# Scan phase of a language-model tower: channel convolution on TensorE, norm statistics two blocks ahead, other step schedule

**Profiler page.** The page is one execution under the profiler, slowest core; times in us unless marked ns, Lnnn a source line. Parts: engine busy times, 40 slices in busy tenths (PEclk is TensorE's granted clock), DMA queues, the critical chain, the costliest instruction groups (busy, mean ns, idle before and its releaser), DMA issues. The chain is left out here.

```text
span 3512.1 us, 45024 instructions
## 1 busy us (share of the span) xinstructions
PE 2845.4 (81%) x12060; PEld 1612.5 (46%) x12061; DVE 2009.4 (57%) x3188; ACT 1398.5 (40%) x2445; POOL 1997.7 (57%) x1133
## 2 busy tenths in 40 slices
PE   4679999847877887787878787878766669999998
PEld 3557777611222221222212221222125669999998
DVE  2212332249789878888898888888847721111111
ACT  1212222235555555455545454455423323333332
POOL 5401111137788877887779777877857733333333
PEclk8869999958888888888888888888875589999999
DMA  4300000023213321223213221222213367776675
GB/s 118 94 14 14 13 13 13 10 78 111 94 49 102 102 92 62 98 90 102 84 66 102 93 99 48 98 95 81 76 50 109 103 159 162 162 162 163 163 164 117
DMA packets 182580, 318.20 MB, mean 91 GB/s; under 512 B 29828, under 2 KB 84765, under 8 KB 182278
## 3 DMA queue, kind: packets, MB, share of 16 engines
q1 hardware_dynamic: 153734, 285.28, 26.8%
q0 software_dynamic: 28800, 32.40, 5.0%
HBM read 245.60 MB, written 59.48 MB: 87 GB/s over the span
## 5 line engine op out<-in xcount | busy, mean ns | idle before, releaser
L778 POOL TENSOR_TENSOR arena<-arena 128x1024 f32<-128x1024 f32 x336 | 787.0, 2355 | 150.5 <-PE ps L1260 150.5
L1879 DVE TENSOR_TENSOR_SCAN ps<-ps,arena 128x1024 f32<-128x1024 f32 x288 | 658.5, 2286 | 222.7 <-ACT ps L1464 210.7
L1260 PE MATMUL ps<-arena,fold 128*32 128x512 f32 x1536 | 465.3, 693 | 343.6 <-DVE arena L1870 194.2
L1464 ACT ACTIVATE ps<-arena,nega 128x510 f32<-128x510 f32 x768 | 492.0, 673 | 24.6 <-DVE arena L1879 17.3
L708 POOL DMA_INDIRECT out_dram<-arena x136 | 212.0, 1559 | 466.2 <-DMA out_dram<-arena 233.0
L1205 PE MATMUL ps<-arena,wconv 128*96 128x512 f32 (+1 forms) x704 | 413.7, 706 | 2.1 <-DVE arena L1820 2.1
L959 PE MATMUL ps<-arena 96*128 96x128 f32 x3264 | 388.2, 276 | 0.0
L959 PEld LDWEIGHTS ps<-arena 96*128 96x128 f32 x3264 | 384.0, 193 | 0.0
L1260 PEld LDWEIGHTS ps<-arena,fold 128*32 128x32 f32 x1536 | 61.8, 115 | 676.2 <-issue 403.8
L1885 DVE TENSOR_TENSOR arena<-ps,arena 128x1024 f32<-128x1024 f32 x288 | 352.6, 1224 | 11.0
L1405 ACT ACTIVATE arena<-ps 128x768 f32<-128x768 f32 x136 | 110.2, 810 | 453.9 <-PE ps L959 453.9
(11 more groups left out here) (250 smaller groups left out, 4436.7 us busy)
## 6 DMA issues: line engine op xcount, KB each, us to landing
arena<-w_dram SPq DMA_DIRECT2D x136, 576.0 KB, 4.6
arena<-dt_scratch SPq DMA_DIRECT2D x192, 256.0 KB, 3.0
arena<-u_scratch SPq DMA_DIRECT2D x192, 256.0 KB, 3.5
arena<-bc_scratch SPq DMA_DIRECT2D x120, 256.0 KB, 3.7
arena<-slots_scratch SPq DMA_DIRECT2D x136, 97.0 KB, 3.3
dt_scratch<-arena SPq DMA_DIRECT2D x48, 256.0 KB, 3.6
u_scratch<-arena SPq DMA_DIRECT2D x48, 256.0 KB, 4.1
out_dram<-H SPq DMA_DIRECT2D x16, 384.0 KB, 2.6
```

The source lines that it names most:

```text
L778: nc.gpsimd.tensor_tensor(hb[k % HRING], ub[q % 2], Bb[j][m].unsqueeze(1).broadcast_to([P, 2, BT]), ALU.mult)\
L1260: last = nc.tensor.matmul(ps[r:r + 32, 4, :], fold[:, :], hb[k % HRING][:, s, :], start=(m == 0), stop=(m == GROUPS - 1))
L1464: last = nc.scalar.activation(ps[:, b + s, :].rearrange("p (s t) -> p s t", s=SPB)[:, :, 1:SEQ], dtb[q % 2][:, s, :].rearrange("p (s t) -> ...
L1879: V.tensor_tensor_scan(out=buf if k in ON_POOL else da, data0=da, data1=buf, initial=0.0, op0=ALU.mult, op1=ALU.add).then_inc(scan.sem, 1)
```

**Starting point.**

- median of the runs: 3507.34 us
- profiled execution, its own time: 3513.94 us
- its span: 3512.1 us
- TensorE matmul busy: 2845.4 us (81%)
- VectorE busy: 2009.4 us (57%)
- ScalarE busy: 1398.5 us (40%)
- GpSimd busy: 1997.7 us (57%)
- mean granted TensorE clock: 0.861

**Computes.**

```
xn  = layernorm(x)
x_gcn = xn @ gcn_w + conv1d_7taps(xn) + biases
xm, z = split(xn @ m_in_w)                 # 384 channels each
xm  = silu(depthwise_conv_4taps(xm) + m_conv_b)
dt, B, C = split(xm @ m_xproj_w);  dt = softplus(dt @ m_dt_w + m_dt_b)
h_t = exp(dt_t * A) * h_{t-1} + dt_t * B_t * xm_t     # 16 states per channel
y   = (sum_n h * C + m_D * xm) * silu(z);  x_mamba = y @ m_out_w
gate = sigmoid(x_gcn @ gate_gcn_w + x_mamba @ gate_mamba_w + biases)
out = layernorm((gate * x_gcn + (1 - gate) * x_mamba) @ out_w + out_b + residual)
```

**Change tried.** The depthwise convolution is folded into the input projection: `wcx` holds the projection's weights times each tap, and TensorE adds up six matmuls per channel tile over shifted columns (18 per block in place of 6); the twelve VectorE operations of the convolution go, and its bias goes into ScalarE's silu. The mean and variance of a block are taken two blocks ahead, and the small operations on them run on ScalarE. The products with C are on GpSimd in four steps of a block instead of six. In those four steps the decays lie in a spare pair of rows in SBUF, in the others in two PSUM pairs in turn; ScalarE issues the decay first in each step. TensorE's units (convolution, z projection, output projection of the scan, gate, graph convolution) are given to other steps, the gate is kept in SBUF first (`gate_act`) and its tanh is taken there. VectorE adds the skip term between scan and product of steps 8, 16 and 0, one step earlier than before. The ScalarE function table is loaded at a set place. Set-up gets the tap weights spread over all partitions by a DMA, and three multiplications.

```diff
-ON_POOL = (3, 7, 11, 15, 19, 23)
-GCN_AT = {11: 2, 14: 2, 15: 2, 16: 1, 17: 2, 18: 2, 19: 2, 20: 2, 21: 2, 22: 1, 23: 1}
+ON_POOL = (5, 8, 13, 16)
+SPARE = (5, 8, 13, 16)
+GCN_AT = {16: 4, 17: 1, 18: 4, 19: 2, 21: 2, 22: 3, 23: 3}
 GCN_TAIL = 19
+CONV_AT = {4: 4, 5: 1, 6: 4, 8: 3, 10: 3, 11: 3}
+CONVS = 18
...
+def decay_home(k):
+    return 4 if k in SPARE else 2 * (sum(n not in SPARE for n in range(k)) % 2)
...
+        def conv_in(pe, i, j, a, b):
+            for n in range(a, b):
+                f, r = divmod(n, CTAPS + CTAPS // 2)
+                if n == 0:
                     pe.wait_ge(xnT_kept.sem, xnT_kept.at(i))
+                elif f == 2 and r == 0:
+                    pe.wait_ge(gt_kept.sem, gt_kept.at(i - 2))
+                k, tap = (0, r) if r < CTAPS else (1, 2 * (r - CTAPS))
+                last = nc.tensor.matmul(ps[:, 5 + f, :], wcx[:, r, f * P:(f + 1) * P], xnT[j][0:P, k, :, tap:tap + SEQ],
+                                        start=(r == 0), stop=(r == CTAPS + CTAPS // 2 - 1))
+                if r == CTAPS + CTAPS // 2 - 1:
+                    last.then_inc(in_ready.sem, 1)
...
+        def body_pe(pe, i, j, front=True, back=True, front2=True):
+            done = conv = 0
             for k in range(STEPS):
+                if k == 0:
+                    z_proj(pe, i, j, 2)
                 if back:
                     if k == 0:
-                        gcn(pe, i - 1, 1 - j, GCN_TAIL, GCN_TAIL + 2)
+                        gcn(pe, i - 1, 1 - j, GCN_TAIL, GCN_TAIL + 1)
                     if k == 1:
-                        gcn(pe, i - 1, 1 - j, GCN_TAIL + 2, 2 * CPROD)
-                    if k == 3:
-                        mamba_out(pe, i - 1)
-                    if k in (9, 10):
-                        gate_pe(pe, i - 1, k - 9, front)
-                    if k == 16:
+                        gcn(pe, i - 1, 1 - j, GCN_TAIL + 1, 2 * CPROD)
+                    if k in (3, 5):
+                        mamba_out(pe, i - 1, 1 - j, (k - 3) // 2)
+                    if k in (7, 9):
+                        gate_pe(pe, i - 1, (k - 7) // 2)
+                    if k == 17:
                         out_pe(pe, i - 1, front)
...
+                    n = CONV_AT.get(k, 0)
+                    conv_in(pe, i + 1, 1 - j, conv, conv + n)
...
         def body_act(act, i, j, front=True, back=True, front2=True):
             for k in range(STEPS):
+                ahead = k + DA_AHEAD
+                if ahead < STEPS:
+                    if ahead not in SPARE:
+                        decay(act, i, ahead)
+                    if ahead + 1 in SPARE:
+                        decay(act, i, ahead + 1)
+                elif front:
+                    decay(act, i + 1, ahead - STEPS)
...
-                if k + DA_AHEAD < STEPS:
-                    decay(act, i, k + DA_AHEAD)
-                elif front:
-                    decay(act, i + 1, k + DA_AHEAD - STEPS)
...
         def norm_c(dve, i):
...
-            V.tensor_scalar(pvC[:, 0, :], mvC[:, :, 1], EPS, None, ALU.add)
-            V.tensor_scalar(pvC[:, 1, :], mvC[:, :, 1], 1.0 + EPS, EPS * EPS, ALU.mult, ALU.add)\
-                .then_inc(pv_c.sem, 1)
-
-        def nb_dve(dve, i, j):
-            dve.wait_ge(rs_c.sem, rs_c.at(i))
-            dve.wait_ge(xn_c.sem, xn_c.at(i - 1))
-            V.scalar_tensor_tensor(out=nbC, in0=mvC[:, :, 0], scalar=-1.0, in1=rsC[j][:, 1, :],
-                                   op0=ALU.mult, op1=ALU.mult).then_inc(nb_c.sem, 1)
-
-        def conv_dve(dve, i, j, f):
-
-            dve.wait_ge(in_ready.sem, in_ready.at(i, f + 1))
...
+        def body_dve(dve, i, j, front=True, back=True, front2=True):
             for k in range(STEPS):
                 scan_dve(dve, i, j, k)
+                if k in (8, 16):
+                    y_dve(dve, i, j, k // 8 - 1)
+                if back and k == 0:
+                    y_dve(dve, i - 1, 1 - j, 2)
+                if k not in ON_POOL:
+                    product_dve(dve, i, j, k)
+                if front2 and k == 20:
+                    norm_c(dve, i + 2)
```

More of the change, by code:

```diff
@@ L80, in pool_steps, with decay_before @@
     return sum(n in ON_POOL for n in range(k + 1))
+def decay_home(k):
+    return 4 if k in SPARE else 2 * (sum(n not in SPARE for n in range(k)) % 2)
+def decay_before(k):
+    n = (k - 1) % STEPS
+    while decay_home(n) != decay_home(k):
+        n = (n - 1) % STEPS
+    return n
+assert (STEPS - len(SPARE)) % 2 == 0 and set(SPARE) <= set(ON_POOL)
 def nth(steps, name):
@@ L298, in build @@
         flat = lambda v: v.rearrange("p a b -> p (a b)")
-        n2w, n2b = (carve(P, D) for _ in range(2))
+        n2w, n2b = wo[:, :], lnbrow[:, :]
         zero4 = carve(P, 4)
-        half = carve(P, 1)
-        sp1 = carve(P, DT3, BT)
-        up_ = carve(P, DT3, BT)
+        half, eps1, eps2 = (carve(P, 1) for _ in range(3))
+        nrsC, nrsO = carve(P, TPB), carve(P, TPB)
+        front_rows = carve(P, 2 * DT3, BT)
+        sp1 = front_rows[:, 0:DT3, :]
+        spare = front_rows[:, 4:6, :]
+        u_row = lambda f: front_rows[:, (4, 5, 3)[f], :]
+        cwb = front_rows.rearrange("p a b -> p (a b)")[:, 0:CTAPS * DI].rearrange("p (a b) -> p a b", a=CTAPS)
         zs = carve(P, DT3, BT)
@@ L833, in body_gp @@
                     hc_gp_step(gp, i, j, k)
-                if front and k == 1:
-                    rs_c_step(gp, i + 1, 1 - j)
-                if back and k == 1:
+                if back and k == 0:
                     yz_gp(gp, i - 1, 1 - j, 1)
-                if back and k == 6:
+                if front2 and k == 21:
+                    rs_c_step(gp, i + 2, j)
+                if back and k == 10:
                     diff_gp(gp, i - 1)
-                if back and k == 12:
+                if back and k == 14:
                     fuse_gp(gp, i - 1)
@@ L845, in body_gp @@
                     yz_gp(gp, i, j, 0)
-                if back and k == 18:
+                if back and k == 19:
                     root_o(gp, i - 1)
-                if back and k >= 21:
-                    tail_gp(gp, i - 1, k - 21)
+                if back and k == 22:
+                    tail_gp(gp, i - 1, 0)
+                if back and k == 23:
+                    tail_gp(gp, i - 1, 1)
+                    tail_gp(gp, i - 1, 2)
         @block.gpsimd
@@ L1186, in dt_proj @@
             pe.wait_ge(low_kept.sem, low_kept.at(i))
[L1187 to L1190, removed]
+            for f in range(DT3):
+                nc.tensor.matmul(ps[:, 5 + f, :], wdt[:, f * P:(f + 1) * P], low[32:32 + RANK + 1, :],
                                  start=True, stop=True).then_inc(dt_ready.sem, 1)
@@ L1211, in front_pe, with mamba_out, gate_pe @@
             transposes_c(pe, i)
-            for f in range(DT3):
-                in_proj(pe, i, j, f)
+            conv_in(pe, i, j, 0, CONVS)
             x_proj(pe, i, j)
             dt_proj(pe, i)
[L1217 to L1227, removed]
+            z_proj(pe, i, j, 0)
+            z_proj(pe, i, j, 1)
+        def mamba_out(pe, i, j, m):
+            if m == 0:
+                pe.wait_ge(yz.sem, yz.at(i))
+                pe.wait_ge(gcn_kept.sem, gcn_kept.at(i))
+            else:
+                pe.wait_ge(mo_kept.sem, mo_kept.at(i, m))
+            for k in range(DT3):
+                last = nc.tensor.matmul(ps[0:KP, 7, :], wmo[:, k, m * KP:(m + 1) * KP], xm[j][:, k, :],
+                                        start=(k == 0), stop=(k == DT3 - 1))
+            last.then_inc(mo_ready.sem, 1)
+        def gate_pe(pe, i, m):
             if m == 0:
@@ L1338, in _ @@
             body_pe(pe, 0, 0, back=False)
-            with pe.Fori(0, NB // 2 - 1) as ii:
+            with pe.Fori(0, NB // 2 - 2) as ii:
                 for j in (1, 0):
                     body_pe(pe, 2 * ii + (1 if j else 2), j)
-            body_pe(pe, NB - 1, 1, front=False)
+            body_pe(pe, NB - 3, 1)
+            body_pe(pe, NB - 2, 0, front2=False)
+            body_pe(pe, NB - 1, 1, front=False, front2=False)
             gcn(pe, NB - 1, 1, GCN_TAIL, 2 * CPROD)
-            mamba_out(pe, NB - 1)
             for m in range(KT):
-                gate_pe(pe, NB - 1, m, False)
+                mamba_out(pe, NB - 1, 1, m)
+            for m in range(KT):
+                gate_pe(pe, NB - 1, m)
             out_pe(pe, NB - 1, False)
@@ L1439, in body_b_act, with decay_buf, reset, decay @@
                 att_act(act, i + 1)
-        def reset(act, b):
-            nc.scalar.activation(ps[:, b:b + 2, :].rearrange("p a (s t) -> p a s t", s=SPB)[:, :, :, 0:1],
+        def decay_buf(k):
+            b = decay_home(k)
+            return spare if k in SPARE else ps[:, b:b + 2, :]
+        def reset(act, k):
+            nc.scalar.activation(decay_buf(k).rearrange("p a (s t) -> p a s t", s=SPB)[:, :, :, 0:1],
                                  zero4.rearrange("p (a s t) -> p a s t", a=2, s=SPB), ACT.Copy)
```

(91 more changed lines are left out.)

330 lines of the change are left out of this document (157 added, 173 removed).

**Effect.** Change in run time: -2.3%.

The kernel after takes 3429.18 us (median of four runs, 3418.95 to 3431.22) against 3508.28 us for the kernel before in the same comparison: 79 us less, a ratio of 0.977 with a 95% interval of 0.9749 to 0.9791. The profiled execution of the kernel after has a span of 3426.8 us, against 3512.1 us.

What follows compares the result with a forecast made beforehand. VectorE paced the old 113.0 us block period; afterwards three engines lie between 85 and 104 us per block. A period of 103.5 us, 9.5 us less, saves 152 us over sixteen blocks: about 3355 us, range 3270 to 3450.

Steps and rivals of the forecast that it cites:

- The sum: Scan phase, per block: VectorE's floor 85 us, GpSimd 88, TensorE 104; period taken as 103.5 us, 9.5 us less.
- queueing behind TensorE: Scan phase: waiting behind TensorE's longer turns eats some of VectorE's 14 us relief; no separate size given.
- The relief: VectorE in the scan phase: 16.7 us per block removed, two products of 1.22 us come back, floor from 99 to 85 us.
- The old period: Scan phase before the change: first scans of successive blocks at 1849.05 and 1962.07 us, a period of 113.0 us.
- TensorE got more clock when busier: TensorE in the scan phase: a busier engine should be granted more clock than 0.85; no size given.
- Its waits before the state sums: TensorE in the scan phase: its old waits of 153.7 us, 89.1 of them behind the skip step, should shrink.
- the case for the other side: Scan phase: TensorE at 104 us keeps 14 to 16 us of waits per block; period about 119, time about 3600; slower 0.13.

**Why the forecast held, and why only half of its gain came.**

**Direction and range.** Forecast was 3355 us, between 3270 and 3450; measured 3429 us. The kernel got faster, but by 79 us instead of 152.

**The main cause of what was measured.** Per block of the scan phase (means over thirteen blocks) VectorE's work fell from 99.6 to 89.1 us and its waits for ScalarE's decays from 13.2 to 4.7 us; against that, two new waits for TensorE came up, 6.1 us for a state sum ahead of the skip step (the addition of m_D * xm) and 7.1 us for the output projection of the block before, where it had been under 1 us. So blocks follow each other at 108.9 us and not at 115.5. The wait for the projection ate about half of what the change could have brought: with the projection alone moved one place earlier in TensorE's order (to the end of step 16, ahead of that step's state sum) the kernel took 3336.3 us, 93 us less, and a block 102.5 us. Its chain is visible in one block. In four steps the decays lie in SBUF, and the scans there hold up GpSimd's products (two took 6.75 us, not 4.7). GpSimd comes 4.4 us late to the product of step 16, some 2 us of it from this; TensorE idles 3.45 us before the state sum and is then granted half its clock, and the projection behind it takes 5.03 instead of 2.77 us. With the decays of the four steps put back in PSUM and all else kept, the kernel took 3330.0 us; with both edits 3322.4 us and 102.3 us a block, so it is in the main one loss and not two.

**The steps of the forecast that failed.** The sum took 14.3 us of work per block off VectorE and let queueing behind TensorE eat about 5 of it.

| per block, us | VectorE's work | the rest | period |
|---|---|---|---|
| forecast | 85 | 18.5 | 103.5 |
| before | 99.6 | 15.9 | 115.5 |
| after | 89.1 | 19.8 | 108.9 |
| after, projection one place earlier | 89.1 | 13.4 | 102.5 |
| after, decays of the four steps back in PSUM | 85.0 | 17.3 | 102.3 |

The relief was too large: 10.5 us were measured, 3.8 less. The sum kept the old length of every instruction that stays, while the diff moves the decays of four steps to SBUF, where a scan takes 3.22 us instead of 2.28, 3.7 us per block. The queueing came out near its 5 us only by luck. The rest of a block grew by 3.9 us, but as the sum of two larger moves: the waits for the decays fell by 8.5 us, and 13 us of waits for TensorE came up. The forecast named queueing behind TensorE, but neither of these two waits, though the diff shows both moves: the projection from step 16 to 17, the skip step from behind a product to ahead of it. With the decays back in PSUM, work and rest came out near the forecast's: it fits a kernel without the SBUF rows.

Of the 73 us that were missing, the period makes 45 (6.7 us less per block instead of 9.5, sixteen times) and the set-up, which was not in the sum, 11: the first scan moved from 762.5 to 773.6 us. The rest lies in the first and last blocks, behind the phase, and between the profiled executions and the medians.

**Scans and GpSimd.** The Trainium skill, "SBUF — State Buffer", section "Who interferes with whom", says that a VectorE instruction with two SBUF inputs contends with a GpSimd instruction that reads SBUF, and that issue order decides which of the two blocks. The trace agrees: with the decays back in PSUM the scans took 2.28 instead of 3.22 us and GpSimd's products 2.36 instead of 2.54 us. GpSimd was forecast at 88 us of work per block and had 92.3; with the decays back in PSUM it had 88.6.

**The old period.** 113.0 us was read from two scans of one block; over thirteen blocks the mean is 115.5.

**What was right.** TensorE got more clock when busier (0.85 to 0.91 over thirteen blocks, with 91.8 us of work in a block of 115.5 and 98.2 in one of 108.9). Its waits before the state sums shrank from 153.7 to 61.3 us per 900 us, and VectorE's behind the decays from 102.7 to 38.2. So the case for the other side, TensorE at 104 us per block with its old waits and no better clock, did not come.

**Where the gain came from is only partly settled.** The removed VectorE work is not it by itself. In the kernel before, moving the convolution alone gave 3552 us and moving the norm alone 3507 (no clear change): 8.1 and 6.8 us of work per block were gone, and came back as waits. In the new kernel, with the convolution put back on VectorE (97.0 us of work per block) or ScalarE's decays issued last in each step again, the time changed by 5 and 9 us, neither of them clear. The earlier skip step with GpSimd's products in other steps, done alone in the kernel before, took 22 us off; but there VectorE's work fell by 2.7 us per block, because small operations on four columns got shorter, and the rest of a block stayed at 15.8 us, so no gain from shorter loops is shown by it. In the new schedule work does turn into time: with a third of the convolution matmuls left, the convolution on VectorE took 97 us more than none at all, 7.6 us of work and 6.6 us of period per block. Which part of the new schedule makes that difference the runs do not say; the spread of TensorE's units over the steps was not tried by itself.

**What to carry to other kernels.**

When a change relieves the busiest engine of a loop, price the instructions that stay as well: here four scans per block got longer because one input moved from PSUM to SBUF. Then look in the diff for every unit that changes its place in another engine's order, and ask what stands ahead of it there and who waits for it: here one place in TensorE's order was worth 93 us, more than the whole change. In the old schedule, work removed from the busiest engine came back as waits for its neighbours, so price a part by the wait that ends last, not by its busy time. And when a run is to show that a wait was worth something, compare the engine's work as well: it can change where nobody touched it. Take a period from the mean of many blocks.

**What the runs showed of the hardware.**

A third place for the decays, in SBUF for the scans of four steps, cost more than it gave: 0.94 us on each of four scans (3.22 against 2.28), up to 2.1 us on one (4.42), and 0.18 us on the mean GpSimd product. Giving it up took 99 us off, and 14 us where the projection had been moved already.

The clock: after 3.45 us without matmuls TensorE was granted 0.50 to 0.55 of full speed, about the 1.2 GHz level, for the 6.7 us of work that followed, and 1.00 (2.4 GHz) right after. In the kernel before, 8.66 us of waiting were followed by four records that took 1.92 us at a granted clock of 0.50; they take 1.05 at full clock:

```profile
1944.24 1.92 PE L1260 MATMUL ps<-arena,fold 128*32 128x512 f32 x4 [8.66 <-DVE arena L1870]
1944.24:1946.10 1.86, 1.86 (x5) 0.20 (x5) 1.86 (x1) 0.00 (x0) 0.00 (x0) 0.50 0.89 307
```

The Trainium skill, "TensorE: Matmul & The Clock Gate", section "What's actually happening", says that the throttled state is the default and activity releases it; the rows agree. So a wait of TensorE in front of a critical unit was paid twice here, as idle time and as a projection that took 5.03 us where 2.77 were enough.

Small operations of VectorE beside a busy GpSimd: in the kernel before, one on 128x4 elements took 4.13 us in the mean of thirteen blocks and another of the same kind and size 0.15 us. In one block the first ended at 1111.27 us, together with the third of three GpSimd instructions that ran beside it:

```profile
1105.44 5.83 DVE L1804 SCALAR_TENSOR_TENSOR arena<-arena 128x4 f32<-128x4 f32 x1 [0.42 <-POOL arena L746]
1105.33 1.31 POOL L792 TENSOR_TENSOR arena<-arena 128x512 f32<-128x512 f32 x1
1106.56 4.69 POOL L778 TENSOR_TENSOR arena<-arena 128x1024 f32<-128x1024 f32 x2
```

With an earlier skip step and other steps for GpSimd's products the first took 0.76 us and the second 1.13. On these rows the cost of such an operation goes with its place beside GpSimd's, not with its size.
